# Exponentials in PSUM and a rebuilt border between the layers of a two-layer kernel on one Trainium2 core

## The chip, the cores and the metric

The kernel runs on one core of one Trainium2 chip. Its time is device microseconds (us), the median of the runs shown. The engines are TensorE (PE, its weight loads PEld), VectorE (DVE), ScalarE (ACT), GpSimd (POOL) and SyncE (SP, which here issues most of the DMAs; POOL and ACT issue some).

## The reference

The input x has 8 batches of 128 tokens with 512 features, all in float32. The work is two layers, each added to its input:

- First layer. Each batch is multiplied by one of 16 adapter matrices, chosen by an index. The result goes through a dense product with a bias, plus a mixture of low-rank experts: products z with the experts' first factors, router logits, a softmax over the active experts, and a product of the weighted z with the second factors.
- Second layer. Attention with 32 query heads and 8 key heads of width 128. Each batch has 512 cached keys and values in 16 pages that a table names, and 128 new ones. Queries and new keys are normalised and rotated by position. Cached keys at or past the batch's length are masked. The output projection is followed by a Hadamard rotation, a rounding to 8-bit floats by row, a dense product, scales and a bias.

```python
x = x + ffn0(x @ w[adapter].T)          # base product + sum_e alpha_e * (z_e @ B_e),  alpha = softmax(log(prior) + logits)
o = softmax(mask(rope(norm(q)) @ k_all.T * scale)) @ v_all        # 8 batches x 8 key heads x 4 query heads
x = x + fp8(fwht(o @ Wo.T)) @ w8.T * sx * scales + bias
```

## The kernel before

The program is two blocks, one after the other: `first_layer` and `attention_and_last`. At the end of a block every engine waits for every other. Inside a block each engine runs its own list of instructions in a fixed order, written out by hand, step by step (`run_steps`), and semaphores join the engines. `ev["name"]` is such a semaphore; `st.past(d)` is its value once step number + d is done, and `st.has(d, n)` says whether that step exists. There is no planner: what stands first in an engine's list is issued first, and a wait holds back everything behind it on that engine.

Products in float32 are made as three products of a high and a low part (`split3`, lines 160 to 162): `w_hi` and `w_lo`, `x1t` with both parts, and so on. The high part is a cast by ACT (POOL for the values), the low part a subtraction by DVE or POOL.

First layer. Step v of 0 to 9 works on up to four batches at once. PE makes the adapter product of batch v (L441), the base product of batch v-1 (L160 to 162 on `ct_hi`, `ct_lo`), the transpose of the weighted z of batch v-2 (L428), its low-rank product (L457) and the transposes of the layer's result (L478). DVE adds base product and bias (L733), adds the low-rank part (L741, tile `x1`), makes the router's softmax and the weighted z (`zs`), the mask row (L792) and the low part of the transposed result (L805). The softmax is a chain of small instructions on tiles of 128 rows and 16 columns, each waiting for the one before it:

```python
nc.scalar.activation(expl[:, :], logit[:, :], ACT.Exp, bias=ntop[:, :])            # L504, ACT
nc.vector.tensor_tensor(alpha[:, :], expl[:, :], times[:, :], ALU.mult)            # L774, DVE
nc.vector.reduce_sum(total[:, :], alpha[:, :], AX)                                 # L776
nc.vector.reciprocal(rtotal[:, :], total[:, :])                                    # L778
nc.vector.tensor_scalar(alpha[:, :], alpha[:, :], rtotal[:, :], LORA_SCALE, ...)   # L780
nc.vector.tensor_tensor(zs, z_bank[q], alpha, ALU.mult)                            # L784, one input in PSUM
```

`expl`, `times` and `alpha` are in SBUF, `z_bank` is in PSUM. L428 waits for `zs`. Meanwhile POOL makes low parts of weights (L605), the rotation tables (L618, four instructions), adds biases (L626, L646) and gathers cached values by indirect DMAs (`gather_values`, L186, four to a set). ACT also issues the stores of tables (L530, L531) and results (L538, L539) to DRAM. The second layer loads them from there.

The border. While steps 8 and 9 of the first layer finish the last batches, they also begin the attention of batches 0 and 1, whose results stay in SBUF. PE makes the projections of batch 0 in step 8 and of batch 1 in step 9 (`first_projections`: a half of 512 columns for the queries, then one of 256 for key and value). In step 9 DVE rotates queries and key of batch 0 (`rotate_queries`, `rotate_key`, L202 to L215), POOL adds the two rotated parts (L635, `qk_sum`), and PE transposes the queries (L473). POOL gathers the values of batch 1 in step 8, ahead of L646 and L635. The last instruction of the first block is DVE's L805 for batch 7.

The second block starts with step -1 and step 0. SP loads the rotation table of batch 1 (L896), stores the result of batch 7 to DRAM (L900, L901), waits until that store has landed, and only then loads the transposed result of batch 2 (L909), a table, a piece of weights and the 16 pages of keys of batch 1 (L175). In step 0 PE transposes the new key of batch 0 (L964), after ACT and DVE have made high and low parts of the cached keys (L1173, L1377). The parts of the new key follow (L1185, L1379), and then come the scores (L1034). In step 1 PE makes the projections of batch 2, transposes the probabilities that POOL has normalised (L1311, L1003), and the second of these sets of transposes waits for the key parts of batch 1 (L1379, `kn_lo`). From step 2 on each of the 64 steps (8 heads x 8 batches) repeats the same pattern. After the last one the rest of the second layer follows.

## Time and profile before

| | |
|---|---|
| time, median of 3 runs (lowest, highest) | 1253.26 us (1252.02, 1257.17) |
| the profiled execution's own time, and its span | 1251.79 us, 1249.7 us |
| mean granted TensorE clock, share of full speed | 0.986 |
| PE busy | 1197.8 us (96%) |
| DVE busy | 987.6 us (79%) |
| POOL busy | 951.0 us (76%) |
| ACT busy | 742.7 us (59%) |

The profile is of one execution. Its span runs from the first to the last instruction, 2.1 us less than that execution's own time. The page cuts the span into 40 slices: PE is busy for nine tenths or more from the sixth slice to the thirty-seventh, nearly all of it the attention. It is less busy in four of the first five slices (up to 156 us, with the first layer and the border) and in the last three. The granted clock is below nine tenths only in the second, the fourth and the fifth slice. A timeline row gives start, duration, engine, line, operation and tiles, and in brackets how long the engine stood idle before it and what ended that.

### The profile page before, as it was taken

The numbers are of one execution on the slowest core, as the hardware profiler recorded it, in microseconds if no ns is written. First come the engines' busy times: TensorE is split into PE (matmuls) and PEld (weight loads), VectorE is DVE, ScalarE is ACT, GpSimd is POOL, SyncE is SP. The second block draws the span as 40 slices with busy tenths as digits, with TensorE's granted clock in tenths as the row PEclk, the third lists the DMA queues.
The fourth block names the chain that finished last, engine by engine and source line by source line (L and its number), as shares of the span: only waits on it lengthen the run. The fifth ranks groups of instructions, "written<-read, shape, count | busy, mean of one in ns | idle before, by whom it ended". The sixth has DMA issues, their size and how long they took to land.

```text
span 1249.7 us, 30342 instructions
## 1 busy us (share of the span) xinstructions
PE 1197.8 (96%) x7096; PEld 1049.3 (84%) x7096; DVE 987.6 (79%) x2214; ACT 742.7 (59%) x1994; POOL 951.0 (76%) x1116
## 2 busy tenths in 40 slices
PE   6797899999999999999999999999999999999887
PEld 5695788888888888888888888888888888888765
DVE  5754788888888888888788888888888888788757
ACT  4123566666666666666666666666666666666522
POOL 3657888887888888887888888888888887888425
PEclk9897899999999999999999999999999999999999
DMA  7755454444444444444444444444444444443003
GB/s 297 270 173 197 130 152 122 108 121 124 120 120 116 118 107 115 124 122 120 119 115 109 111 124 123 121 120 116 117 106 118 124 120 121 114 116 84 18 18 101
DMA packets 203641, 155.22 MB, mean 124 GB/s; under 512 B 157145, under 2 KB 157274, under 8 KB 202594
## 3 DMA queue, kind: packets, MB, share of 16 engines
q1 hardware_dynamic: 191952, 130.35, 38.1%
q0 software_dynamic: 8192, 16.79, 5.0%
q10 hardware_dynamic: 3474, 7.81, 1.6%
q8 instruction: 9, 0.15, 0.1%
q14 instruction: 14, 0.11, 0.0%
HBM read 144.35 MB, written 10.51 MB: 124 GB/s over the span
## 4 chain that ended last, share of the span: by engine, by line
PE 83%; DVE 2%; POOL 2%; issue 2%; SPq 1%; ACT 1%; DMA 0%; DVEq 0%; POOLq 0%; ACTq 0%
PE slot L1034 17%; PE ring_pair L1003 11%; PE slot L162 7%; PE slot L160 7%; PE slot L161 7%; PE o_bank L160 6%; PE o_bank L161 6%; PE o_bank L162 6%; PE wo_bank L160 5%; PE wo_bank L162 5%; PE wo_bank L161 5%; PE ring_pair L1077 2%; POOL vraw L186 1%; SPq L175 1%; PE slot L1110 1%
## 5 line engine op out<-in xcount | busy, mean ns | idle before, releaser
L186 POOL DMA_INDIRECT vraw<-in_v_rows,rows x256 | 252.1, 985 | 115.9 <-issue 61.1
L1159 ACT CAST pt_hi<-ring_pair 128x512 fp32r<-128x512 f32 x320 | 187.4, 586 | 191.4 <-PE ring_pair L1003 189.8
L1311 POOL TENSOR_SCALAR prob<-prob,rsum 128x640 f32<-128x640 f32 x256 | 228.5, 912 | 60.5 <-DVE rsum L1437 60.4
L1219 ACT ACTIVATE prob<-score,nbias,rms 128x640 f32<-128x640 f32 x256 | 236.3, 923 | 41.4 <-DVE nbias L1431 41.1
L1359 DVE TENSOR_TENSOR pt_lo<-ring_pair,pt_hi 128x512 fp32r<-128x512 f32 x320 | 218.9, 684 | 43.9 <-ACT pt_hi L1159 43.7
L1427 DVE CUSTOM_DVE_ANT_0 score<-slot,mask 128x640 f32<-128x640 f32 x256 | 208.1, 813 | 2.2 <-PE slot L1034 2.2
L1003 PE MATMUL ring_pair<-ident,prob 128*128 128x128 f32 x1280 | 192.5, 273 | 4.7 <-POOL prob L1311 2.5
L1003 PEld LDWEIGHTS ring_pair<-ident,prob 128*128 128x128 f32 x1280 | 157.4, 141 | 40.6 <-POOL prob L1311 3.1
L160 PE MATMUL slot<-w_hi,x1ts 128*128 (+1 forms) x512 | 178.2, 348 | 0.0
L162 PE MATMUL slot<-w_hi,x1ts 128*128 (+1 forms) x512 | 172.7, 337 | 0.0
L161 PE MATMUL slot<-w_lo,x1ts 128*128 (+1 forms) x512 | 172.5, 337 | 0.0
L1034 PE MATMUL slot<-kt_hi,ct_hi 128*128 128x320 f32 x512 | 139.1, 353 | 3.1 <-ACT front L1200 1.7
L160 PE MATMUL o_bank<-pt_hi,v_hi 128*128 128x512 f32 x320 | 132.8, 415 | 3.4 <-DVE pt_lo L1359 3.4
L161 PE MATMUL o_bank<-pt_lo,v_hi 128*128 128x512 f32 x320 | 127.1, 397 | 0.0
L162 PE MATMUL o_bank<-pt_hi,v_lo 128*128 128x512 f32 x320 | 126.6, 396 | 0.0
L1034 PE MATMUL slot<-kt_hi,ct_lo 128*128 128x320 f32 x512 | 117.9, 312 | 0.0
L1034 PE MATMUL slot<-kt_lo,ct_hi 128*128 128x320 f32 x512 | 116.9, 310 | 0.0
L1396 DVE TENSOR_TENSOR w_lo<-raw,w_hi 128x640 f32 (+1 forms) x64 | 116.0, 1813 | 0.0
L1283 POOL TENSOR_TENSOR front<-front 128x640 f32<-128x640 f32 x63 | 98.8, 1568 | 20.2 <-DVE front L215 20.2
L160 PEld LDWEIGHTS slot<-w_hi,x1ts 128*128 128x128 f32 x512 | 96.3, 188 | 19.3 <-issue 0.2
L160 PE MATMUL wo_bank<-w_hi,o_hi 128*128 (+1 forms) x256 | 106.8, 417 | 3.0 <-DVE o_lo L1364 3.0
L162 PEld LDWEIGHTS slot<-w_hi,x1ts 128*128 128x128 f32 x512 | 96.2, 188 | 11.6
(193 smaller groups left out, 2652.9 us busy)
## 6 DMA issues: line engine op xcount, KB each, us to landing
x1ts<-x1t_scratch SPq DMA_DIRECT2D x62, 512.0 KB, 3.7
raw<-in_weights SPq DMA_DIRECT2D x71, 320.0 KB, 5.9
mask<-mask_scratch SPq DMA_DIRECT2D x64, 320.0 KB, 3.4
kraw<-in_k_pages SPq DMA_DIRECT2D x1024, 16.0 KB
rope<-rope_scratch SPq DMA_DIRECT2D x64, 256.0 KB, 3.0
wc<-in_adapter_w SPq DMA_DIRECT2D x8, 1024.0 KB, 7.3
vraw<-in_v_rows,rows POOLq DMA_INDIRECT x256
x1t_scratch<-x1t ACTq DMA_DIRECT2D x5, 512.0 KB, 3.9
```

The lines of the kernel that those rows point to most:

```text
L160: nc.tensor.matmul(out, a_hi, b_hi, start=first and j == 0, stop=False)
L161: nc.tensor.matmul(out, a_hi, b_lo, start=False, stop=False)
L162: done = nc.tensor.matmul(out, a_lo, b_hi, start=False, stop=last and j == n - 1)
L186: nc.gpsimd.indirect_dma_start(vraw[:, c, :], None, t["v_rows"], bass.IndirectOffsetOnAxis(rows[:, c:c + 1], 0)).then_inc(s_v, 16)
L1003: last = nc.tensor.transpose(bank[:, h * S:(h + 1) * S], prob[i1][:, h, kt * 128:(kt + 1) * 128], ident[:, :])
L1034: last = nc.tensor.matmul(halves[:, b, 0:HALF], a, k[:, b * HALF:(b + 1) * HALF], start=first, stop=final)
L1159: nc.scalar.copy(pt_hi[u][:, :], ring[kt % 2][:, :]).then_inc(ev[f"pt_hi_out{kt}"], 1)
L1219: nc.scalar.activation(prob[i0][:, h, :], score[h % 2][:, :], ACT.Exp, bias=nbias[:, h:h + 1], scale=rms[i0][:, h:h + 1], accum_out=psum_r ...
L1311: last = nc.gpsimd.tensor_scalar(prob[i0][:, h, :], prob[i0][:, h, :], rsum[:, h:h + 1], 1.0, ALU.mult, ALU.mult)
L1359: nc.vector.tensor_tensor(pt_lo[u][:, :], ring[kt % 2][:, :], pt_hi[u][:, :].bitcast(F32), ALU.subtract).then_inc(ev[f"pt_lo_out{kt}"], 1)
L1396: nc.vector.tensor_tensor(w_lo[:, bass.ds(at, WC)], raw[i1][:, :], w_hi[:, bass.ds(at, WC)].bitcast(F32), ALU.subtract).then_inc(ev["w_lo_ ...
L1427: nc.vector.tensor_tensor_reduce(out=by_half(score[h % 2][:, :]), in0=by_bank(slot[st.parity(1 + h)][:, :])[:, :, 0:HALF], in1=by_half(mas ...
```

## The change

1. The exponentials of the router (`expl`) move from an SBUF tile into PSUM, to the place of the logits that they replace. Four columns of one value each become one tile.
2. ACT stores the two tables of a batch (`table_stores`) ahead of the router's exponential instead of at the end of the step, apart from the other stores.
3. POOL gathers the values of batch 1 at the end of step 7 instead of in step 8.
4. In step 8 ACT also casts the cached keys of batch 0 and copies value and key parts of the projection. DVE makes the low part of these keys, the base sum of batch 7 and the rotations of batch 0, all of which stood in step 9 or in the second block.
5. In step 9 PE makes the low-rank product of batch 7 and the query transposes of batch 0 between the two halves of the projection of batch 1. At its end it transposes the new key of batch 0 and ACT and DVE split it. Step 0 of the second block has none of these any more.
6. SP loads the rotation table of batch 1 in the first block. Key parts `kt_hi`, `kt_lo` live in memory that both blocks share. One wait for stores of the first layer stands one step earlier.

```diff
-def first_projections(nc, shared, u):
+def first_projections(nc, shared, u, between=None):
...
     for a, b in ((0, G * D), (G * D, WP)):
+        if a and between:
+            between()
         last = split3(nc, shared.slot[1 - u][:, a:b],
...
-        expl = sb("expl", [128, NE])
+        expl = [z[:, ZCOLS:ZCOLS + NE] for z in z_bank]
...
+                    sp.wait_ge(s_tab[1], 32)
+                    sp.dma_start(shared.rope[1][:, :], flat(rope_dram[1:2])).then_inc(shared.s_rope[1], 16)
...
+                def last_adapter_and_queries():
+                    adapter_product()
                     pe.wait_ge(ev["qk_sum"], step_done(0))
                     pe.wait_ge(ev["base_out"], step_done(B - 1))
                     pe.wait_ge(ev["zs_out"], step_done(B - 1))
                     for h in range(G):
                         last = nc.tensor.transpose(shared.ring[1][:, h * S:(h + 1) * S], shared.qk_rot[:, h * D:(h + 1) * D], ident[:, :])
                     last.then_inc(ev["q_put"], 1)
+                if st.fixed and st.value == B + 1:
+                    pe.wait_ge(ev["x1t_lo"], step_done(1))
+                    pe.wait_ge(ev["ct_lo_out"], step_done(B - 1))
+                    first_projections(nc, shared, 1, last_adapter_and_queries).then_inc(ev["proj"], 1)
+                elif st.has(-2, B):
+                    adapter_product()
...
+                if st.fixed and st.value == B + 1:
+                    pe.wait_ge(ev["k_rot_out"], step_done(0))
+                    nc.tensor.transpose(shared.ring[0][:, 0:S], shared.k_rot, ident[:, :]).then_inc(ev["kn_put"], 1)
...
-                    nc.scalar.activation(expl[:, :], logit[:, :], ACT.Exp, bias=ntop[:, :]).then_inc(ev["expl_out"], 1)
+                    nc.scalar.activation(expl[q], logit[:, :], ACT.Exp, bias=ntop[:, :]).then_inc(ev["expl_out"], 1)
...
+                if not (st.fixed and st.value == B + 1):
+                    table_stores()
                 if st.has(-1, B) and not (st.fixed and st.value in (1, B)):
                     router_exp()
                 if st.fixed and st.value == B + 1:
+                    act.wait_ge(ev["q_put"], step_done(0))
+                    nc.scalar.copy(shared.qt_hi, shared.ring[1]).then_inc(ev["q_hi"], 1)
                     act.wait_ge(ev["qk_sum"], step_done(0))
                     act.wait_ge(ev["rms_out"], step_done(0))
                     nc.scalar.activation(shared.k_rot, ...
+                if st.fixed and st.value == B:
+                    act.wait_ge(shared.s_k[0], 16 * NPP)
+                    nc.scalar.copy(shared.kt_hi[:, 0:L], shared.kraw[0][:, :]).then_inc(ev["kc_hi"], 1)
+                    first = shared.slot[1]
+                    act.wait_ge(ev["proj"], step_done(0))
+                    nc.scalar.copy(shared.vn[0], first[:, WP - D:WP]).then_inc(ev["vn_out"], 1)
+                    nc.scalar.activation(shared.sq[:, G * D:(G + 1) * D], first[:, G * D:(G + 1) * D], ACT.Square, ...
...
+                if st.fixed and st.value == B + 1:
+                    act.wait_ge(ev["kn_put"], step_done(0))
+                    nc.scalar.copy(shared.kt_hi[:, L:KEYS], shared.ring[0][:, 0:S]).then_inc(ev["kn_hi"], 1)
...
                 if st.fixed and st.value == B:
                     pool.wait_ge(ev["rope_out"], st.past(-1))
                     nc.gpsimd.memset(shared.attn[:, x1_at + 2 * DM:], 0.0)
-                    gather_values(nc, t, shared.rows[1], shared.vraw[1], shared.s_v[1])
...
+                if st.fixed and st.value == B - 1:
+                    gather_values(nc, t, shared.rows[1], shared.vraw[1], shared.s_v[1])
...
-                if st.fixed and st.value == B + 1:
-                    dve.wait_ge(shared.s_rope[0], 16)
-                    dve.wait_ge(ev["proj"], step_done(0))
-                    rotate_queries(...).then_inc(ev["q_parts"], 1)
-                    dve.wait_ge(ev["sq_k"], step_done(0))
-                    rotate_key(...).then_inc(ev["k_parts"], 1)
...
                 if last_base:
                     first_sum()
+                    dve.wait_ge(ev["kc_hi"], step_done(0))
+                    nc.vector.tensor_tensor(shared.kt_lo[:, 0:L], shared.kraw[0][:, :], shared.kt_hi[:, 0:L].bitcast(F32), ...
+                    base_sum(-1)
+                    dve.wait_ge(shared.s_rope[0], 16)
+                    dve.wait_ge(ev["proj"], step_done(0))
+                    rotate_queries(...).then_inc(ev["q_parts"], 1)
+                    dve.wait_ge(ev["sq_k"], step_done(0))
+                    rotate_key(...).then_inc(ev["k_parts"], 1)
...
+                if st.fixed and st.value == B + 1:
+                    dve.wait_ge(ev["kn_hi"], step_done(0))
+                    nc.vector.tensor_tensor(shared.kt_lo[:, L:KEYS], shared.ring[0][:, 0:S], shared.kt_hi[:, L:KEYS].bitcast(F32), ...
...
-                    sp.dma_start(rope[1][:, :], flat(rope_dram[1:2])).then_inc(s_rope[1], 16)
...
-                if st.has(0, STEPS):
+                if st.has(0, STEPS) and not (st.fixed and st.value == 0):
                     act.wait_ge(s_k[st.parity()], st.loads(0, NPP))
...
-                        if st.fixed and st.value == 1:
+                        if st.fixed and st.value == 0:
                             act.wait_ge(shared.s_st[0], 16 * B)
```

The condition `not (st.fixed and st.value == 0)` is added in the same way to `key_transpose()` on PE, to the cast of the new key on ACT and to the two low parts of the keys on DVE.

## Rows read from the trace of the kernel before

**Rows 1.** Stretches: engines' busy us (instructions), granted clock, DMA share, GB/s.

```profile
37.76:43.30 5.54, 5.54 (x34) 5.54 (x35) 3.41 (x18) 0.27 (x1) 0.00 (x0) 0.69 0.03 11
...
57.31:62.82 5.51, 0.00 (x1) 0.01 (x1) 5.37 (x6) 0.59 (x1) 4.42 (x7) 0.68 1.02 375
...
106.20:112.60 6.40, 1.10 (x9) 0.89 (x9) 1.97 (x3) 1.49 (x4) 4.88 (x6) 0.84 0.45 171
```

**Rows 2.** Timeline of the first layer: start us, duration us, engine, line, operation, tiles.

```profile
34.10 2.61 DVE L774 TENSOR_TENSOR alpha<-expl,times 128x16 f32<-128x16 f32 x1 [0.38 <-ACT expl L504]
...
35.42 1.25 POOL L646 TENSOR_TENSOR x1b<-attn,biases 128x512 f32<-128x512 f32 x1
...
37.76 0.33 PE L428 MATMUL zt_bank<-ident,zs 128*128 128x128 f32 x1 [3.31 <-DVE zs L784]
37.92 5.37 PE L441 MATMUL slot<-xt,wc 128*128 128x128 f32 x32
...
48.60 3.81 PE L441 MATMUL slot<-xt,wc 128*128 128x128 f32 x32
...
56.05 5.72 DVE L774 TENSOR_TENSOR alpha<-expl,times 128x16 f32<-128x16 f32 x1 [0.38 <-ACT expl L504]
56.09 1.55 POOL L605 TENSOR_TENSOR w_lo<-raw,w_hi 128x640 fp32r<-128x640 f32 x1
...
62.82 0.48 PE L428 MATMUL zt_bank<-ident,zs 128*128 128x128 f32 x1 [5.51 <-DVE zs L784]
63.09 5.21 PE L441 MATMUL slot<-xt,wc 128*128 128x128 f32 x32
```

**Rows 3.** Lines of the router: count, duration ns min/median/max, first and last start.

```profile
L774 DVE TENSOR_TENSOR alpha<-expl,times x8: 175/176/5718, 20.8 to 94.1; 128x16 f32<-128x16 f32 x8
...
L784 DVE TENSOR_TENSOR zs<-ring_pair,alpha x4: 290/291/291, 37.4 to 95.0; 128x128 f32<-128x128 f32 x4
...
L780 DVE TENSOR_SCALAR alpha<-alpha,rtotal x8: 234/234/364, 21.6 to 94.7; 128x16 f32<-128x16 f32 x8
```

**Rows 4.** Timeline of steps 8 and 9 of the first layer.

```profile
95.69 1.90 POOL L618 TENSOR_TENSOR rope_a<-attn 128x128 f32<-128x128 f32 x4 [6.42 <-DMA mask_scratch<-mask_a]
...
100.88 0.48 PE L160 MATMUL slot<-w_hi,x1ts 128*128 128x512 f32 x1
...
102.94 0.68 DVE L202 TENSOR_TENSOR front<-slot,rope 128x512 f32<-128x512 f32 x1
...
103.76 0.28 PE L160 MATMUL slot<-w_hi,x1ts 128*128 128x256 f32 x1
...
104.40 0.34 DVE L215 TENSOR_TENSOR front<-slot,rope 128x64 f32<-128x64 f32 x2
...
104.53 0.94 POOL L186 DMA_INDIRECT vraw<-in_v_rows,rows  x1 [0.30 <-issue]
...
105.13 1.02 PE L457 MATMUL xt_bank<-lora_b,zst 128*128 128x512 f32 x2
...
106.70 1.54 POOL L635 TENSOR_TENSOR front<-front 128x640 f32<-128x640 f32 x1
...
108.30 0.66 PE L473 MATMUL ring_pair<-ident,front 128*128 128x128 f32 x4 [2.15 <-POOL front L635]
...
111.44 0.68 DVE L805 TENSOR_TENSOR x1t<-xt_bank,x1t 128x512 fp32r<-128x512 f32 x1
```

**Rows 5.** Timeline of the first two steps of the second block.

```profile
112.41 0.33 SPq L896 DMA_DIRECT2D rope<-rope_scratch  x1
...
119.89 9.34 SPq L175 DMA_DIRECT2D kraw<-in_k_pages  x16
...
126.92 3.13 POOL L1311 TENSOR_SCALAR prob<-prob,rsum 128x640 f32<-128x640 f32 x4
...
133.01 1.11 PE L1003 MATMUL ring_pair<-ident,prob 128*128 128x128 f32 x4 [2.25 <-DVE kt_lo L1379]
```

**Rows 6.** The chain that ended last, in order of time: start us, us, what.

```profile
113.26 3.97 DMA x1t_scratch<-x1t
```

More of the change, by code:

```diff
@@ L457, in body @@
                     nc.tensor.matmul(xt_bank[:, :], zst[:, :], lora_b[:, :], start=True, stop=True).then_inc(ev["lora_put"], 1)
+                def last_adapter_and_queries():
+                    adapter_product()
+                    pe.wait_ge(ev["qk_sum"], step_done(0))
+                    pe.wait_ge(ev["base_out"], step_done(B - 1))
+                    pe.wait_ge(ev["zs_out"], step_done(B - 1))
+                    for h in range(G):
+                        last = nc.tensor.transpose(shared.ring[1][:, h * S:(h + 1) * S], shared.qk_rot[:, h * D:(h + 1) * D], ident[:, :])
+                    last.then_inc(ev["q_put"], 1)
+                if st.fixed and st.value == B + 1:
[4 more added lines that the diff above has]
+                    adapter_product()
                 if st.has(-1, B) and not last_base and not (st.fixed and st.value == 1):
@@ L466, in body @@
                     first_projections(nc, shared, 0).then_inc(ev["proj"], 1)
-                if st.fixed and st.value == B + 1:
-                    pe.wait_ge(ev["qk_sum"], step_done(0))
-                    pe.wait_ge(ev["base_out"], step_done(B - 1))
-                    pe.wait_ge(ev["zs_out"], step_done(B - 1))
-                    for h in range(G):
-                        last = nc.tensor.transpose(shared.ring[1][:, h * S:(h + 1) * S], shared.qk_rot[:, h * D:(h + 1) * D], ident[:, :])
-                    last.then_inc(ev["q_put"], 1)
                 if st.has(-2, B):
@@ L514, in body @@
                     first = shared.slot[1]
-                    act.wait_ge(ev["proj"], step_done(0))
-                    nc.scalar.copy(shared.vn[0], first[:, WP - D:WP]).then_inc(ev["vn_out"], 1)
-                    nc.scalar.activation(shared.sq[:, G * D:(G + 1) * D], first[:, G * D:(G + 1) * D], ACT.Square,
-                                         accum_out=shared.ssum[:, G:G + 1]).then_inc(ev["sq_k"], 1)
                     act.wait_ge(ev["q_parts"], step_done(0))
@@ L727, in body, with base_sum @@
                 p, q = st.parity(), st.parity(-1)
-                if st.has(-2, B):
-                    dve.wait_ge(ev["y_put"], st.past(-2))
-                    dve.wait_ge(ev["xb_out"], st.past(-2))
+                def base_sum(d):
+                    u = st.parity(d)
+                    dve.wait_ge(ev["y_put"], st.past(d))
+                    dve.wait_ge(ev["xb_out"], st.past(d))
                     for (a, b), (lo, hi) in y_parts:
-                        last = nc.vector.tensor_tensor(xn[p][:, lo:hi], yz[p][:, a:b], xn[p][:, lo:hi], ALU.add)
+                        last = nc.vector.tensor_tensor(xn[u][:, lo:hi], yz[u][:, a:b], xn[u][:, lo:hi], ALU.add)
                     last.then_inc(ev["base_out"], 1)
+                if st.has(-2, B) and not (st.fixed and st.value == B + 1):
+                    base_sum(-2)
                 def first_sum():
@@ L985, in body @@
                     projections(1)
-                elif st.has(0, STEPS):
+                elif st.has(0, STEPS) and not (st.fixed and st.value == 0):
                     key_transpose()
@@ L1182, in body @@
                     act.sem_inc(ev["w_hi_out"], 1)
-                if st.has(0, STEPS):
+                if st.has(0, STEPS) and not (st.fixed and st.value == 0):
                     act.wait_ge(ev["kn_put"], st.past())
@@ L1374, in body @@
                     attn_lo(0)
-                if st.has(0, STEPS):
+                if st.has(0, STEPS) and not (st.fixed and st.value == 0):
                     dve.wait_ge(ev["kc_hi"], st.past())
```

33 lines of the change are left out of this document (17 added, 16 removed).

## The prediction

> **What bounds the kernel now.** I read the page's slices first: PE is at nine tenths or more from 156 us on, and the steady steps of the attention are the same before and after, so the change can act only in the first 140 us. There I cut the span into stretches where PE stands still. The reader is to see three kinds in [rows 1]. In 57.31 to 62.82 PE does nothing at all, though DVE and POOL are busy, and right after such a stretch (37.76 to 43.30) PE is busy throughout at a granted clock of 0.69. In 106.20 to 112.60, at the border, it is busy 1.10 of 6.40 us. The timeline says who is late. In the first layer it is `zs`, and behind it one instruction: L774, which multiplies 16 columns, is busy 2.61 us in one step and 5.72 us in another [rows 2], against a median of 0.176 us [rows 3]. It ends each time just when a row of POOL instructions ends: 34.10 + 2.61 = 36.71, and L646 ends at 35.42 + 1.25 = 36.67; the other one outlasts seven POOL instructions, of which L605 is the first. So L774, whose two inputs and output lie in SBUF, was held off by POOL until POOL stood idle. PE's wait for `zs` is 3.31 and 5.51 us. At the border the chain of waits says more than the stretches: from 113.26 [rows 6] to 133.01 [rows 5] what ends last is not PE but SP: the store of batch 7's result, 3.97 us to land, three loads, 16 page loads (9.34 us), the key parts, and only then the transposes at 133.01. PE's own waits inside that stretch are covered by it. What counts is when the first block ends.
>
> **The change, part by part.** All times are those of the profiled execution, 1251.79 us; the median of three is 1253.26, 1.47 above.
>
> Exponentials to PSUM. L774 then has one input in SBUF and one in PSUM, as L784 has, and L784 takes between 0.290 and 0.291 us [rows 3], in the same chains. The cost of reading PSUM I take as nothing: L784 needs 0.29 us for 128 columns with PSUM, L780 0.234 for 16 without, so it is within 0.1 us a step either way. The next instruction that can be held is L780, SBUF to SBUF: three of its eight take 0.36 us, up to the end of one POOL instruction, against 0.234 [rows 3]. I let it wait for the POOL instruction that runs then.
> First hold: without it L780 starts 2.43 us earlier, at 34.72, and waits until L646's predecessor ends at 35.42; `zs` follows 0.45 us later and L428 starts at 35.95, not 37.76: 1.8 us (2.43 if L780 is not held). PE then waits 1.5 us, not 3.31. Before L473 it waited 2.15 us and did four transposes in 0.66 [rows 4], the fast rate, so the clock should stay up, and the 32 adapter products take 3.81 us, not 5.37 [rows 2]: another 1.56.
> Second hold: 5.54 us less; L780 starts at 56.66, L605 runs until 57.64; L428 at 58.15, not 62.82: 4.67 (5.51 if not held, PE being free from 57.31). The products take 3.81, not 5.21: 1.40.
> Sum 9.4 us, 10.9 at most; without the two clock terms 6.5. Is something else late instead? The DMA engines are full in 57.31 to 62.82 but have a share of 0.03 in 37.76 to 43.30 [rows 1], so loads can move forward into the gaps. POOL's row of work is not shorter, but after it POOL only waits.
> The Trainium skill (SBUF — State Buffer, Who interferes with whom) says that a VectorE instruction with two SBUF inputs contends with a GpSimd instruction that reads SBUF, and one with at most one does not outside the two-port modes, for which it lists `tensor_scalar`. L784's 0.291 us agrees [rows 3]. It also says that whichever starts first has the ports; here L774 started 0.04 us ahead of L605 and was the one that waited [rows 2], so the measurement decides. By that order L774 was not held by POOL, its 5.72 us has another cause that the change may leave, and the sum is the border's alone (a rival below).
>
> Table stores ahead of the exponential. They cost ACT's queue two issues, in a stretch where it waits for the router anyway: nothing. What they bring: the wait of 6.42 us before L618 at 95.69, for a table store to land [rows 4], ends some 4 us earlier.
>
> The gather of batch 1. Four instructions of 0.94 us with 0.30 between them [rows 4], 4.96 us, leave step 8, where L635 stood behind them, and go into that wait, which began at 89.27: they end at 94.2, and L618 starts then instead of at 95.69. Without this cover L618 and the biases behind it would be up to 5 us late, and DVE's base sum with them.
>
> The border. PE's order from 100.88 on [rows 4]: half a projection 2.88 us (to 103.76), low-rank product 1.02, four query transposes 0.66, second half 1.37 (103.76 to 105.13 before), four result transposes 0.6: 107.3 plus gaps. In time for them: the rotations, six instructions of 1.80 us from L202 to L215, can start when batch 0's projection is done, some 100.6, not 102.94; L635 starts at their end, 102.45, not 106.70, and ends at 104.0, before PE wants the queries at 104.8. Behind the result transposes follow ACT's cast 0.6, L805 0.68 and the new key's low part 0.3: the block ends at 108.9, not at 111.44 + 0.68 = 112.12. That is 3.2 us. The steps that move in all count: PE's key transpose runs beside ACT's cast; ACT's cast of the cached keys and DVE's low part of them fall in 96 to 98, where both wait for PE. This low part has two SBUF inputs, so POOL can hold it, as L774, until POOL idles at about 100.4; then the rotations start 0.8 us late and PE about 0.4: bounds 0 and 0.4, I take 0, since it starts in the middle of POOL's work and six of eight L774 were not held.
> In the second block SP's first load is gone: the store moves from 0.85 us after the start (113.26 - 112.41) to 0.43. So the store goes 3.6 us earlier, and as everything up to 133.01 hangs on it, L1003 starts at 129.4. Next late would be POOL's normalisation, which ended at 130.05 [rows 5]; with the block's start it moves to 126.8 or before, so it isn't. The new key's work, gone from step 0, was under SP's chain and brings no more than it cost: nothing. The wait for stores that now stands one step earlier is met: the last of them are issued about 104, some 4 us to land, and the first exponential comes after 113. Bounds 3.0 (the low part held) and 4.5 (ACT and DVE closer behind PE than I let them).
>
> Sum: 9.4 + 3.6 = 13.0 us, 1238.8 against the profiled time, 1240.3 against the median. The length of a hold must differ between executions, so I go between: **1239.5 us**. Own range: 10.9 + 4.5 gives 1236.4; 6.5 + 3.0 and the median's 1.47 give 1243.8.
>
> **The rivals.**
> The holds stay: they have another cause, or pass to L780, which is held as long as L774 was. For it: L780 did take 0.36 us beside POOL, and the place in the skill names its kind. Against it: it was never held beyond one instruction. L780 at 34.72 held to 36.67 gives L428 at 37.15, 0.6 us, and as much in the other step, with the clock lost as before. 1253.3 - 1.2 - 3.6 = 1248.5; with another cause 1249.7.
> The border gives nothing: another chain ends the first block, as the landing of the last tables for which SP waits, or the pages are late. For it: all of PE's waits there were already covered once. Against it: tables are stored earlier than before, and SP issues one load less. 1251.8 - 9.4 = 1242.4, or 1243.9 by the median.
> One hold only: the holds depend on a start within a tenth of a microsecond of a POOL instruction's [rows 2], so other executions may have only the short one. 1253.3 - 3.4 - 3.6 = 1246.3.
> Slower: L780 inherits the hold everywhere that POOL is busy, not only in the two steps. That is three steps more, those with 0.36 us; each costs at least 2.43 us and 1.4 of clock, 3.8. 1253.3 - 4.8 + 11.4 = 1259.9. From the second such step on it is slower than before. Against it: these three L780 and their POOL neighbours keep their places.
>
> **How the numbers follow.** Forecast 0.60, border gives nothing 0.14, holds stay 0.14, one hold 0.07, slower 0.05. A measurement of this kernel tells about 0.5%, 6.3 us, from no change: below 1247.0 is faster. Faster: 0.60 + 0.14 + 0.04 of the one hold = 0.78; within it 0.14 + 0.03 = 0.17; slower 0.05. The range from 1236 to 1249.5 takes in all but the slower case and a little on both sides, together below 0.2.
>
> **What would show it.** Right: all eight L774 below 0.3 us, L780 below 1.2; no wait of PE for `zs` above 2 us; the adapter products of all later steps at 3.8 us. At the border: L635 ahead of the end of PE's low-rank product, four query transposes between two halves of the projection, 8 us from the start of that projection to the end of the block instead of 11.2, the store 0.4 us after the block's start, and 19.75 us from there to the second set of transposes of step 1, as before (133.01 - 113.26). Wrong: an L780 or the keys' low part of several microseconds; PE waiting for wc loads or `x1t_lo` in steps 3 to 9; a stretch from the store to those transposes that grew by what the block became shorter; and any difference in the steady steps.

## The result, and the profile after

The changed kernel takes 1247.2 us (median of 11 runs, 1243.3 to 1251.7); the kernel before takes 1256.9 us beside it (11 runs, 1252.0 to 1259.0). The ratio is 0.9943, with a 95% interval of 0.9928 to 0.9958: 7.2 us less, 5.3 to 9.0 (the plain medians differ by 9.7; the text goes by the ratio and its interval). That is faster, and about half of what was forecast (1253.26 to 1239.5, 13.8 us). The profiled execution takes 1247.48 us, with a span of 1245.4 (1251.79 and 1249.7 before); the mean granted clock is 0.989 (before 0.986). The profiled execution of the kernel before is quicker than each of its eleven timed runs, so gains that are counted from its trace can come out smaller than those in the times.

The instruction that held the first layer up is short everywhere now: all eight products (L795, L774 before) take 0.17 or 0.18 us. The hold has not gone. It stands two rows further down. The timeline of VectorE in step 4 (start us, duration us, engine, line, operation, output and inputs; in brackets the idle time before and what ended it):

```profile
55.43 0.17 DVE L795 TENSOR_TENSOR alpha<-ring_pair,times 128x16 f32<-128x16 f32 x1 [0.35 <-ACT ring_pair L514]
55.64 0.17 DVE L797 TENSOR_REDUCE column<-alpha 128x1 f32<-128x16 f32 x1
55.84 0.16 DVE L799 RECIPROCAL column<-column 128x1 f32<-128x1 f32 x1
56.04 5.12 DVE L801 TENSOR_SCALAR alpha<-alpha,column 128x16 f32<-128x16 f32 x1
61.19 0.29 DVE L805 TENSOR_TENSOR zs<-ring_pair,alpha 128x128 f32<-128x128 f32 x1
```

GpSimd's row beside it, without a gap in it:

```profile
55.48 1.56 POOL L629 TENSOR_TENSOR w_lo<-raw,w_hi 128x640 fp32r<-128x640 f32 x1
57.01 1.68 POOL L642 TENSOR_TENSOR rope_a<-attn 128x128 f32<-128x128 f32 x4
58.65 1.25 POOL L650 TENSOR_TENSOR xn<-xn,biases 128x512 f32<-128x512 f32 x1
59.87 1.25 POOL L669 TENSOR_TENSOR x1b<-attn,biases 128x512 f32<-128x512 f32 x1
```

The normalisation L801 (L780 before) takes 5.12 us for 16 columns, and it ends at 61.16, when L669 ends at 59.87 + 1.25 = 61.12. Before, the product was held 5.72 us in the same place and L780 came after it [rows 2, 3]. So the end is set by GpSimd in both kernels, and only the name of the held row is another. Note L797 and L799 as well: they too read and write SBUF only, beside the same work, and take 0.17 and 0.16 us. In step 2 the same holds of L793, which is a `tensor_scalar` like L801, on one column instead of 16: 0.15 us at 33.71, beside L642 (32.65 to 34.36).

TensorE sees almost the same as before [rows 2]:

```profile
37.21 0.48 PE L430 MATMUL zt_bank<-ident,zs 128*128 128x128 f32 x1 [2.65 <-DVE zs L805]
37.48 5.21 PE L443 MATMUL slot<-xt,wc 128*128 128x128 f32 x32
...
61.54 0.47 PE L430 MATMUL zt_bank<-ident,zs 128*128 128x128 f32 x1 [4.83 <-DVE zs L805]
61.80 5.00 PE L443 MATMUL slot<-xt,wc 128*128 128x128 f32 x32
```

Waits of 2.65 and 4.83 us instead of 3.31 and 5.51, and adapter products of 5.21 and 5.00 us behind them, not the 3.81 of the other steps. The stretches of these products (start:end, length, PE's busy us, instructions, granted clock, DMA share, GB/s):

```profile
37.21:42.80 5.59, 5.59 (x34) 0.70 0.14 55
61.54:67.00 5.46, 5.46 (x34) 0.73 0.06 19
```

TensorE is busy throughout and has 0.70 and 0.73 of its clock, so in part of each stretch it runs at the lower of its two levels, 1.2 GHz, as before (0.69 in [rows 1]).

A third hold has come in, in step 8. First VectorE, then GpSimd:

```profile
93.18 4.20 DVE L801 TENSOR_SCALAR alpha<-alpha,column 128x16 f32<-128x16 f32 x1
```

```profile
92.66 1.69 POOL L642 TENSOR_TENSOR rope_a<-attn 128x128 f32<-128x128 f32 x4
94.32 1.27 POOL L650 TENSOR_TENSOR xn<-xn,biases 128x512 f32<-128x512 f32 x1
95.54 1.80 POOL L654 MEMSET attn<- 128x2048 f32 x1
```

It ends at 97.38, with the memset (97.34). Before, this row of GpSimd began at 95.69 [rows 4], when the router of that step was done; now it begins 3 us earlier.

The border answers to [rows 4 to 6]. The timeline from the summed rotations to the store:

```profile
101.76 1.54 POOL L658 TENSOR_TENSOR front<-front 128x640 f32<-128x640 f32 x1 [1.32 <-DVE front L215]
...
102.42 1.10 PE L454 MATMUL xt_bank<-lora_b,zst 128*128 128x512 f32 x2
...
103.36 0.65 PE L462 MATMUL ring_pair<-ident,front 128*128 128x128 f32 x4
...
105.24 0.60 PE L484 MATMUL xt_bank<-ident,attn 128*128 128x128 f32 x4
...
107.10 0.28 DVE L840 TENSOR_TENSOR kt_lo<-ring_pair,kt_hi 128x128 fp32r<-128x128 f32 x1
...
107.75 0.33 SPq L934 DMA_DIRECT2D x1b_scratch<-x1b  x1
...
108.13 0.43 SPq L935 DMA_DIRECT2D x1t_scratch<-x1t  x1
```

The sum of the rotations (L658, L635 before) now stands ahead of the low-rank product's end, the query transposes (L462) stand between the halves of the projection, and the block ends with the new key's low part at 107.38, 8.0 us after the projection began at 99.40. The store leaves at 108.13 instead of 113.26, 5.13 us earlier. The transposes of the first layer's result in step 8, first here, then in the kernel before:

```profile
89.14 0.60 PE L484 MATMUL xt_bank<-ident,attn 128*128 128x128 f32 x4
```

```profile
90.61 0.60 PE L478 MATMUL xt_bank<-ident,attn 128*128 128x128 f32 x4
```

They are 1.47 us earlier, so 3.66 us are the border's own.

Behind the store, the chain of waits (start us, us, what) and TensorE:

```profile
108.13 3.51 DMA x1t_scratch<-x1t
```

```profile
126.62 1.11 PE L1037 MATMUL ring_pair<-ident,prob 128*128 128x128 f32 x4 [1.20 <-DVE kt_lo L1413]
```

The second set of transposes of step 1 starts 18.49 us after the store, against 19.75 before, at 126.62 instead of 133.01 [rows 5]. The lead of 6.39 us there shrinks to 5.85 within a step, since TensorE stays longer at the lower clock behind it (granted clock 0.56 from 126.62 to 133.50; before, 0.62 in the same work from 133.01 to 139.35). The steady steps keep that lead: 5.8 us at the 41st row of scores (VectorE, L1461), 5.7 at the 201st. The last phase gives 1.5 us of it back (4.2 us are left at the last row of scores, 1176.15 against 1180.32): from 1150 to 1190 the granted clock is 0.91 in this execution, where it was 1.00 before, and 1.00 from 1190 to 1222, where it was 0.95. The spans differ by 4.3 us.

### The profile page after: what moved, and what is told of

Read it like the earlier page. It is cut to its first block, busy times and chain, and to the rows that moved or that the text cites. A ratio compares the mean times of both kernels' runs of the same rounds, so it can differ in the third digit from the quotient of the medians.

```text
span 1245.4 us, 30340 instructions
## 1 busy us (share of the span) xinstructions
PE 1197.8 (96%) x7096; PEld 1048.4 (84%) x7096; DVE 990.6 (80%) x2214; ACT 742.5 (60%) x1994; POOL 949.8 (76%) x1116
## 4 chain that ended last, share of the span: by engine, by line
PE 83%; DVE 2%; POOL 2%; issue 2%; SPq 1%; ACT 1%; DMA 0%; DVEq 0%; POOLq 0%; ACTq 0%
PE slot L1068 17%; PE ring_pair L1037 11%; PE slot L162 7%; PE slot L160 7%; PE slot L161 7%; PE o_bank L160 6%; PE o_bank L161 6%; PE o_bank L162 6%; PE wo_bank L160 5%; PE wo_bank L162 5%; PE wo_bank L161 5%; PE ring_pair L1111 2%; POOL vraw L186 1%; PE ring_pair L998 1%; SPq L175 0%
## 5 line engine op out<-in xcount | busy, mean ns | idle before, releaser
L1461 DVE CUSTOM_DVE_ANT_0 score<-slot,mask 128x640 f32<-128x640 f32 x256 | 208.2, 813 | 3.8 <-ACT prob L1253 2.0
```

The source lines that it names most:

```text
L1461: nc.vector.tensor_tensor_reduce(out=by_half(score[h % 2][:, :]), in0=by_bank(slot[st.parity(1 + h)][:, :])[:, :, 0:HALF], in1=by_half(mas ...
```

## The experiments

Twelve runs, in three groups; kernels of a group ran on one chip beside the kernel before. "Hold" means an instruction of VectorE that takes a multiple of its usual time beside GpSimd. Theory A is throughout: VectorE's operations on SBUF alone, of the kinds of the product, the normalisation and the mask, are held until GpSimd has no more work that it can start; freeing one hands the hold to the next. It was made for the long holds; the steps in which an instruction is let go after some 0.4 us do not follow from it. All ratios are to the kernel before, with 95% intervals. In the diffs `...` stands for lines left out, and `.then_inc(...)` is left off some lines.

**One part of the change alone: the exponentials.**

```diff
-        expl = sb("expl", [128, NE])
+        expl = [z[:, ZCOLS:ZCOLS + NE] for z in z_bank]
...
-    nc.vector.tensor_tensor(alpha[:, :], expl[:, :], times[:, :], ALU.mult)
+    nc.vector.tensor_tensor(alpha[:, :], expl[q], times[:, :], ALU.mult)
```

> The kernel before with the exponentials in PSUM and nothing else of the change. Theory A (the hold on VectorE passes from the product to the normalisation of the weights, which still reads and writes SBUF): the product takes 0.2 us, the normalisation about 2.0 us in step 2 and 5.1 us in step 4, TensorE waits 2.7 and 4.8 us for zs there, and the time is 0.999 of the kernel before (about 1.3 us less). Theory B (the prediction: the normalisation waits for one GpSimd instruction at the most): no wait of TensorE for zs above 2 us, adapter products of 3.8 us, and 0.9925 of the kernel before (9.4 us less).

Measured 0.9971 [0.9962, 0.9980], 1250.5 us. VectorE's timeline of this kernel:

```profile
34.69 2.02 DVE L780 TENSOR_SCALAR alpha<-alpha,rtotal 128x16 f32<-128x16 f32 x1
...
55.84 5.12 DVE L780 TENSOR_SCALAR alpha<-alpha,rtotal 128x16 f32<-128x16 f32 x1
...
92.96 0.23 DVE L780 TENSOR_SCALAR alpha<-alpha,rtotal 128x16 f32<-128x16 f32 x1
```

2.02 and 5.12 us, to the tenth what theory A says; TensorE waits 4.8 us at the longest. The prediction's theory B, 0.9925, lies outside the interval, and so does A's 0.999: the holds are A's, the time is better than A says (4.0 us less by the medians). In the trace the store is 1.93 us earlier (111.33) and the last score 1.9. The traced execution of the kernel before takes 1251.79 us where this group's median of it is 1254.5, which may be the difference. In step 8 nothing is held, so the third hold belongs to the border's part.

**The other part alone: the border.**

```diff
-    nc.scalar.activation(expl[q], logit[:, :], ACT.Exp, bias=ntop[:, :])
+    nc.scalar.activation(unused[:, :], logit[:, :], ACT.Exp, bias=ntop[:, :])
...
-    nc.vector.tensor_tensor(alpha[:, :], expl[q], times[:, :], ALU.mult)
+    nc.vector.tensor_tensor(alpha[:, :], unused[:, :], times[:, :], ALU.mult)
```

> The changed kernel with the exponentials back in SBUF (in the tile `unused`, which is free by then), so that of the change only the border is left. Theory A (the measured gain is the border's, and the exponentials alone give little): the product is held 2.6 and 5.7 us again and perhaps a third time in step 8, the border's own chain is as short as in the changed kernel (8 us from the start of projection 0 to the block's end), and the time is 0.9965 of the kernel before (4.5 us less). Theory B (the gain is the exponentials', the border's chain only moves its waiting to the attention's first products): 0.999 or more.

Measured 0.9944 [0.9931, 0.9957], 1247.4 us: no worse than the whole change, and a larger gain than theory A's 0.9965, which lies outside the interval. B's 0.999 is out. In the trace the product is held 2.62, 5.71 and, in step 8, 3.09 us. That last one shows two kinds of hold one after the other. VectorE, then GpSimd:

```profile
95.27 3.09 DVE L794 TENSOR_TENSOR alpha<-unused,times 128x16 f32<-128x16 f32 x1 [0.37 <-ACT unused L513]
...
98.80 1.31 DVE L800 TENSOR_SCALAR alpha<-alpha,column 128x16 f32<-128x16 f32 x1
```

```profile
97.05 1.28 POOL L649 TENSOR_TENSOR xn<-xn,biases 128x512 f32<-128x512 f32 x1
98.28 1.80 POOL L653 MEMSET attn<- 128x2048 f32 x1
```

The product (two inputs in SBUF) is let go at 98.36, when L649 ends and the memset, which only writes, begins; the normalisation behind it is held again until the memset ends (100.11 against 100.08). The Trainium skill (SBUF — State Buffer, Who interferes with whom) says just this: an instruction with two SBUF inputs contends with GpSimd's reads and not with a GpSimd instruction that only writes, while a `tensor_scalar` in a two-port mode contends with GpSimd without that exception. This trace agrees in both times, 98.36 and 100.11 us; that the normalisation runs in such a mode no run shows.

Over the border itself, from the transposes of step 8 to the store, this kernel takes 19.03 us (91.82 to 110.85), the changed kernel 18.99, the kernel before 22.65 and the exponentials alone 22.41. So the border's 3.4 to 3.7 us do not hang on the exponentials. That this kernel's time equals the whole change's while its store leaves 2.7 us later (110.85 against 108.13) did not fit, and it was run again beside the changed kernel:

> The changed kernel once more, beside the next three on one chip. From the traces, counted at the last score of the attention (1176.1 us against 1180.3 in the kernel before): 4.2 us less than the kernel before, 0.9966, if the last phase after it is alike; 0.994 if the earlier timing holds.

> The border alone once more. Theory A (the exponentials in PSUM give 1.3 us on top of the border, as the traces have it): 1 to 1.5 us above the changed kernel. Theory B (with the border in place they give nothing, since the hold of step 8 takes their gain back): the same as the changed kernel within 0.5 us.

Measured 0.9937 [0.9915, 0.9959] for the changed kernel (1246.8 us) and 0.9952 [0.9930, 0.9973] for the border alone (1247.9 us). The difference of 1.1 us has the size of theory A's, but the intervals overlap widely: what the exponentials add to the border is not resolved in the times. In the traces it is 0.9 us at the last score (1175.5 against 1176.4). For the changed kernel the first of the two expectations, 0.9966, counted from the last score in the traces, lies outside the interval, the second, 0.994, inside: the times show some 3 us more than the traces (7.9 us against 4.2), and that gap stays open.

**The hold taken away from the normalisation too.** The weights before their normalisation go to PSUM, so that each row from the product to the normalisation has an operand there.

```diff
+        weight = [y[:, 512 + L0HALF:512 + L0HALF + NE] for y in yz]
...
-    nc.vector.tensor_tensor(alpha[:, :], expl[q], times[:, :], ALU.mult)
+    nc.vector.tensor_tensor(weight[q], expl[q], times[:, :], ALU.mult)
...
-    nc.vector.tensor_scalar(alpha[:, :], alpha[:, :], rtotal[:, :], LORA_SCALE, ALU.mult,
+    nc.vector.tensor_scalar(alpha[:, :], weight[q], rtotal[:, :], LORA_SCALE, ALU.mult,
```

> The changed kernel with the weights before their normalisation in PSUM too, so that each operation of the router from the product to the normalisation has one operand in PSUM. Theory A (what is held is an operation of VectorE with both its operands in SBUF while GpSimd runs without a pause): the normalisation takes 0.2 to 0.3 us in all eight steps, the hold passes to the next operation of that kind, the mask, for which zs does not wait; TensorE waits under 1 us for zs, the adapter products after it take 3.8 us, at the mask's end x1t_lo comes late and TensorE waits some 1.5 us for it; about 7 us less than the changed kernel, 0.9885 of the kernel before. Theory B (the hold has nothing to do with where the operands lie): normalisation or another operation ahead of zs is still held for 2 to 5 us, and the time is that of the changed kernel, 0.994.

Measured 0.9887 [0.9872, 0.9901], 1238.9 us. VectorE and TensorE in step 4 of this kernel:

```profile
54.00 0.23 DVE L802 TENSOR_SCALAR alpha<-ring_pair,column 128x16 f32<-128x16 f32 x1
54.27 0.29 DVE L806 TENSOR_TENSOR zs<-ring_pair,alpha 128x128 f32<-128x128 f32 x1
54.51 5.01 DVE L814 TENSOR_SCALAR mask_a<-attn,seq_f 128x512 f32<-128x512 f32 x1
```

```profile
54.78 3.75 PE L444 MATMUL slot<-xt,wc 128*128 128x128 f32 x32
...
60.26 1.10 PE L455 MATMUL xt_bank<-lora_b,zst 128*128 128x512 f32 x2 [1.73 <-DVE x1t L836]
```

The normalisation takes 0.23 us, and the next row with only SBUF operands, the mask, takes 5.01 (0.49 when it is free): it ends at 59.52, 0.30 us after GpSimd's row (59.22). `zs` does not wait for the mask, so the adapter products follow at once, at 3.75 us; the low part of the result (L836), queued behind the mask on VectorE, is late by 1.73 us where A said 1.5. Theory B is out. This also answers what the operand has to do with it: the operation, its size, its place and GpSimd's work are the same, and one operand was moved.

**The held row moved out of the way.** As above, and the mask's row stands behind the low part.

```diff
-    nc.vector.tensor_scalar(mask[q][:, 0:L], key_no, seq_f[:, bass.ds(b, 1)], MASKED,
-                            ALU.is_ge, ALU.mult).then_inc(ev["tab_out"], 1)
...
     x1t_j[:, 0:CH * S].bitcast(F32), ALU.subtract).then_inc(ev["x1t_lo"], 1)
+    nc.vector.tensor_scalar(mask[q][:, 0:L], key_no, seq_f[:, bass.ds(b, 1)], MASKED,
+                            ALU.is_ge, ALU.mult).then_inc(ev["tab_out"], 1)
```

> The kernel with the un-normalised weights in PSUM, and with the mask's row moved behind x1t_lo in VectorE's order. Theory A (the hold takes the first operation on SBUF alone, wherever it stands): the mask is held where it stands now and nothing waits for it, TensorE's waits for zs and x1t_lo are under 1 us, some 9 to 10 us less than the changed kernel, 0.986 of the kernel before. Theory B (the first layer's time goes elsewhere, to the clock or to the next wait): no more than the kernel with the weights in PSUM alone, 0.9885 to 0.994.

Measured 0.9874 [0.9857, 0.9891], 1236.4 us, the fastest kernel of the study. Its interval overlaps that of the kernel before it and takes in theory B's 0.9885, so the time alone does not decide between A and B; the traces do. From VectorE in step 4, and from the list of TensorE's waits from 26 to 135 us (waited for: total us, times, longest):

```profile
54.66 3.61 DVE L842 TENSOR_SCALAR mask_a<-attn,seq_f 128x512 f32<-128x512 f32 x1
```

```profile
PE zt_bank L431 <- DVE zs L806: 1.4, 2, 1.1
```

The mask is still held, 3.61 us, and TensorE does not wait for it. The longest wait for `zs` is 1.1 us, where A had under 1, and none for the low part is left. The granted clock of TensorE from 26 to 66 us, first in the changed kernel, then here:

```profile
26.00:66.00 40.00, 31.93 (x212) 0.91 0.70 258
```

```profile
26.00:66.00 40.00, 38.15 (x277) 1.00 0.91 322
```

The transposes of step 8 stand at 79.56 us instead of 90.61 in the kernel before (82.55 with the mask in its old place): 11.05 us, of which the prediction's first part had 9.4 to 10.9.

**Where the hold ends: GpSimd given more work.**

```diff
     nc.gpsimd.tensor_tensor(x1b[p][:, :], x1[p], bias1, ALU.add).then_inc(ev["x1b_out"], 1)
+    if not (st.fixed and st.value >= B):
+        nc.gpsimd.tensor_tensor(shared.attn[:, x1_at + (4 + p) * DM:x1_at + (5 + p) * DM], x1[p], bias1, ALU.add)
```

> The changed kernel with one more GpSimd addition of 1.25 us (a copy of the bias row into unused columns) behind x1b in each of steps 2 to 7. Theory A (an operation of VectorE that is held stays held until GpSimd has run out of work): the normalisation's holds end with the added addition, 3.2 us in step 2 instead of 2.0, 6.4 to 7.6 us in step 4 instead of 5.1, TensorE's waits for zs there grow by as much, and the time is 3 to 5 us above the changed kernel, 0.997 to 0.998 of the kernel before. Theory B (it is held for a certain number of GpSimd's instructions, or up to a certain one): 2.0 and 5.1 us as before, and the time of the changed kernel, 0.994.

Measured 0.9961 [0.9945, 0.9977], 1250.3 us. VectorE and GpSimd in step 4:

```profile
58.52 7.46 DVE L803 TENSOR_SCALAR alpha<-alpha,column 128x16 f32<-128x16 f32 x1
```

```profile
64.70 1.25 POOL L671 TENSOR_TENSOR attn<-attn,biases 128x512 f32<-128x512 f32 x1
```

The hold is 3.23 us in step 2 (2.01 in the changed kernel) and 7.46 in step 4 (5.12), and it ends at 65.98 with the added row (65.95). It follows GpSimd's work: one added row in step 2 (1.22 us more), and two in step 4 (2.34 us more), since the one of step 3 delays GpSimd's start there. The ratio is just below A's range (0.997 to 0.998), and the interval reaches into it; B's 0.994 lies outside. In this run GpSimd's row of step 8 falls on the low part of the cached keys (L822, two inputs in SBUF): it takes 2.58 us from 101.67, to 104.25, where it took 0.68 in the changed kernel, and a memset of GpSimd begins at 103.65. So the hold on the keys' low part that the prediction looked for exists too.

**Where the hold ends: GpSimd made to pause.**

```diff
+    pool.wait_ge(ev["alpha_out"], st.past(-1))
     nc.gpsimd.tensor_tensor(xn[q][:, :], xn[q][:, :], bias0, ALU.add).then_inc(ev["xb_out"], 1)
```

> The changed kernel with one more wait: ahead of the addition of the first bias (xn) GpSimd waits until the weights of that batch are normalised, so that its row has a pause there. Theory A (a pause of GpSimd frees the pair): no hold in step 2 (0.2 to 0.4 us), in step 4 only until the fourth table product ends, some 2.6 us, in step 8 some 1.2 us; TensorE's waits for zs 1 us and 2.5 us instead of 2.7 and 4.8; 3 to 4 us less than the changed kernel, 0.991 of the kernel before. Theory B (the pause has no part in it: VectorE waits for something else that ends at the same time): 2.0, 5.1 and 4.2 us as in the changed kernel, and 0.994 or above.

Measured 0.9911 [0.9879, 0.9942], 1243.1 us. The interval holds both A's 0.991 and B's 0.994, so the traces have to decide. The two engines in step 2, then in step 4:

```profile
34.70 0.23 DVE L802 TENSOR_SCALAR alpha<-alpha,column 128x16 f32<-128x16 f32 x1
...
52.57 2.48 DVE L802 TENSOR_SCALAR alpha<-alpha,column 128x16 f32<-128x16 f32 x1
...
55.33 2.85 DVE L814 TENSOR_SCALAR mask_a<-attn,seq_f 128x512 f32<-128x512 f32 x1
```

```profile
35.07 1.27 POOL L651 TENSOR_TENSOR xn<-xn,biases 128x512 f32<-128x512 f32 x1 [0.84 <-DVE alpha L802]
...
53.76 1.68 POOL L642 TENSOR_TENSOR rope_a<-attn 128x128 f32<-128x128 f32 x4
```

As theory A has it: nothing in step 2, where GpSimd now stands still for 0.84 us; in step 4, where it runs behind, 2.48 us instead of 5.12. There the hold ends at 55.05, with the third of the four products of L642 (0.42 us each from 53.76: 55.02), one product ahead of the pause, where A had the fourth. In step 8 the hold is gone (0.23 us at 86.21), where A had 1.2; GpSimd's row begins only at 89.64 there, after the normalisation. The mask takes the hold over in step 4 (2.85 us).

**The third hold: the gather put back.**

```diff
     nc.gpsimd.memset(shared.attn[:, x1_at + 2 * DM:], 0.0)
+    gather_values(nc, t, shared.rows[1], shared.vraw[1], shared.s_v[1])
...
-    if st.fixed and st.value == B - 1:
-        gather_values(nc, t, shared.rows[1], shared.vraw[1], shared.s_v[1])
```

> The changed kernel with the second gather of the values back in step 8 behind the memset, where the kernel before has it. Theory A (the hold of 4.2 us in step 8 comes with the gather's move, which lets GpSimd's row of that step run beside the router's): the normalisation in step 8 takes 0.2 us; in exchange the sum of the rotated queries and key waits behind the gathers, about 3 us later, and the time is within 3 us of the changed kernel on either side. Theory B (the hold of step 8 comes from elsewhere in the border): 4 us again.

Measured 0.9946 [0.9919, 0.9973], 1248.2 us, not to be told from the changed kernel. VectorE in steps 7 and 8:

```profile
91.07 3.00 DVE L812 TENSOR_SCALAR mask_a<-attn,seq_f 128x512 f32<-128x512 f32 x1
...
96.75 0.23 DVE L800 TENSOR_SCALAR alpha<-alpha,column 128x16 f32<-128x16 f32 x1
```

The normalisation of step 8 is free, as A says. But the hold went to the mask of step 7, 3.00 us, since GpSimd's row now runs there, and from the transposes to the store it takes 19.97 us, 1.0 more than in the changed kernel. So the gather's move set where the third hold falls, and putting it back is no gain. A's price was another one and did not come: the sum of the rotations does not wait behind the gathers, which end at 98.65, but 3.61 us for the rotations themselves, and starts at 103.65 instead of 101.76. In this same row of step 7 GpSimd let the normalisation go after 0.43 us (90.81) and then held the mask past its next instruction, to the end of the memset.

**The border's price without holds.** The kernel before with the two edits of the fastest kernel (weights in PSUM, mask last), border untouched.

> The kernel before, border untouched, with exponentials and un-normalised weights in PSUM and the mask's row last in VectorE's step: the counterpart without the border's rebuilding of the kernel that ran at 0.9874. Theory A (the border's own gain is the predicted 3.6 to 4.5 us once nothing is held): 4 us more than that kernel, 0.9905. Theory B (the border's gain is given back in the attention's first steps or at the end): within 1 us of that kernel, 0.9875 to 0.988.

Measured 0.9889 [0.9867, 0.9910], 1241.2 us, between the two theories and not to be told from either. The stores, first here, then in the fastest kernel:

```profile
102.38 0.42 SPq L903 DMA_DIRECT2D x1t_scratch<-x1t  x1
```

```profile
98.32 0.42 SPq L937 DMA_DIRECT2D x1t_scratch<-x1t  x1
```

4.06 us apart, while their transposes of step 8 are at 79.67 and 79.56. The two kernels ran in different groups, though: their medians are 4.7 us apart, but by their ratios it is 1.9 us. So both were run once more, on one chip:

> The kernel with un-normalised weights in PSUM and the mask last, once more, as the counterpart of the next: 0.986 to 0.9875 of the kernel before, 8 to 10 us below the changed kernel.

> The same without the border's rebuilding. Theory A (the border is worth what the traces show at the last score, 4.7 us): 4 to 5 us above its counterpart. Theory B (the border's gain is given back in the last phase): within 2 us of its counterpart.

Measured 0.9876 [0.9849, 0.9902], 1236.9 us, and 0.9899 [0.9876, 0.9922], 1241.4 us. Here the medians are 4.5 us apart, which is theory A's 4 to 5. At the last score the traces show 4.7 us for the first pair and 3.3 for the second. The ratios' intervals overlap in both pairs, so the times alone do not settle the size; the stores' times, 4.06 and 3.60 us apart, show the border's gain directly.

## Why the prediction was right or wrong

The forecast was 1239.5 us, and 1247.2 us came: what was listed as a rival ("pass to L780, which is held as long as L774 was", 1248.5 us). That rival had the mechanism of the first layer; that its time lies within 1.3 us is in part luck, since it knew neither the third hold nor the 1.26 us gained behind the store.

- **The step that failed** is the first part's "The next instruction that can be held is L780 ... I let it wait for the POOL instruction that runs then." In the two steps it waits for all that GpSimd can start without a pause: 2.01 us and 5.12 us where the sum had 0.70 and 0.98. An L780 of several microseconds was the prediction's own sign of being wrong. With it fell both "holds" (first layer: 1.47 us gained at the transposes, not 9.4) and the two clock terms, as the adapter products behind the waits stayed at 5.21 and 5.00 us.
- **Why the row of before misled.** The three L780 of 0.36 us [rows 3] were read as the most that this row can suffer. But in the two steps with a hold the product ahead of it had taken the whole hold, so L780 had never met GpSimd there. The three come from steps in which GpSimd's row had begun from idle some 3 us earlier. There GpSimd's next instruction followed at once, and L780 was let go all the same; the mask behind it was then held beyond its 0.49 us too, to 1.22 to 1.24. What lets an instruction go after one GpSimd instruction there, and only at the end of the row where GpSimd runs behind, stays open. It is not the row as a whole, since the run with the gather put back has both in one row; the run with the pause shows only that a wait in GpSimd's row cuts the hold short.
- **The cause was right.** That the product was held by GpSimd because all its operands lie in SBUF, and that one operand in PSUM frees it, is shown: 0.17 us for all eight, and 0.23 for the normalisation once it is treated alike. The runs with more work for GpSimd and with a pause show that GpSimd's row sets its end. The 9.4 us of the first part lie between what two other kernels reach, which do to all rows ahead of `zs` what the change did to one: 8.06 us at the transposes with the mask held next, 11.05 with the mask moved.
- **The order of issue.** The Trainium skill (SBUF — State Buffer, Who interferes with whom) says that whoever issues first gets the shared pair for the whole instruction. As the prediction read it, that would bound a wait by one GpSimd instruction. Here L801 outlasted seven GpSimd instructions of four lines, and more when more were added (7.46 us); the measurement decides. The prediction's own evidence on order, L774 0.04 us ahead of L605, does not show what it says: GpSimd was not idle when L774 started at 56.05, its last gather ran until 56.07 (55.12 + 0.95). That a `tensor_scalar` in SBUF can contend at all, which the same section of the Trainium skill lists, weighed too little in the forecast: it got 0.14.
- **The border was right in size and in steps:** 3.66 us against 3.6; 8.0 us from the projection's start to the block's end; the store 0.38 us after the block's start; L658 ahead of the end of the low-rank product. From the transposes to the store it is 3.4 to 4.0 us in each pair of kernels (22.65 to 18.99 in the change, 22.41 to 18.99 beside the exponentials alone, 22.71 to 18.76 without holds). The rival "border gives nothing" is out. (The terms for TensorE's order add up to 107.4, not to the 107.3 that the prediction writes; nothing hangs on it.)
- **A miss beside it:** the table stores and the gather were costed at nothing. They moved GpSimd's row of step 8 from 95.69 to 92.66, and made the third hold of 4.20 us, which moved the first sum to 98.01 and the rotations to 99.87. The prediction had that start right (94.2, less the 1.47 us that the first layer gained) and did not set it beside the router, whose normalisation starts at 93.18. It did look for a hold on the keys' low part (bounds 0 and 0.4), which took 0.68 us; but that one started at 98.61, in a gap of GpSimd's row (97.34 to 98.77), not in the middle of GpSimd's work as the prediction had it. The third hold's own price is small: in the fastest kernel, whose router is not held in that step, the border takes 18.76 us instead of 18.99.
- **After the store** the prediction held 19.75 us constant; 18.49 came: the store landed in 3.51 instead of 3.97 us, and the 16 page loads took 8.53 instead of 9.34. A part (0.54) was lost again to the longer stay at the lower clock. The 1.5 us lost in the last phase of the profiled execution are no step of the change: which stretch there runs at the lower clock differs from run to run of the same kernel too (the changed kernel's second trace has 1.00 from 1150 to 1190, and 0.95 from 1190 to 1222). It is a scatter of the size of several microseconds, which the intervals carry.
- **The rival on the slower side** was not what happened: the three L801 of the other steps stayed at 0.38 or 0.39 us.

## What to carry to other kernels

When an instruction is held by another engine and its operands are moved to free it, list every instruction of the same kind between it and the consumer: the hold goes to the first one left, and its row in the old trace says nothing of what it will suffer, because it was shielded. Free or move them all, up to the one that nobody waits for; here 1.5 us of gain became 11. And where an edit lets an idle engine start earlier, look at whose work it then runs beside.

## What the runs showed of the hardware

- A VectorE `tensor_scalar` of 16 columns with all its operands in SBUF (usually 0.23 us) was held through a whole row of GpSimd instructions: 2.01, 5.12 and 7.46 us, each ending within 0.05 us of the row's last instruction. One operand in PSUM ended that (0.23 us beside the same work). In three other steps of the same kernel it was let go after one GpSimd instruction (0.38 or 0.39 us); what decides is open.
- Not all that works on SBUF alone is held: reductions of 16 columns, and a reciprocal and a `tensor_scalar` of one column, took 0.15 to 0.17 us beside GpSimd's work.
- A `tensor_tensor` with both inputs in SBUF was let go at the start of a GpSimd memset; a `tensor_scalar` was held to the memset's end (98.36 and 100.11 us). A second `tensor_tensor`, the keys' low part in the run with more work for GpSimd, ended 0.60 us after a memset's start.
